# Rows of a table fetched by TensorE: from five sets of five tiles in two PSUM banks to four sets of seven tiles, both columns in one bank, two banks in turn

## The chip, the cores and the metric

The kernel runs on one core of one Trainium2 chip, as one launch. The metric is the device time of a launch in microseconds (us); lower is better. A core has five engines with queues of their own: TensorE (PE, matrix products into PSUM), VectorE (DVE), ScalarE (ACT), GpSimd (POOL, here used to issue indirect DMAs) and SyncE (SP, issues DMAs). PEld is the part of PE that loads the stationary matrix. The engines wait for one another by semaphores.

## The reference, cut to what matters

Four layers of a graph network over 3125 nodes of 128 features and 103125 edges, sorted by target. The part that the change touches lies in the second layer, which gives each edge a weight:

```
feat   = concat(x[src], x[dst])                 # 103125 x 256
h      = gelu(feat @ mlp_w1 + mlp_b1)           # hidden size 64
weight = sigmoid(h @ mlp_w2 + mlp_b2)           # one number for each edge
```

The product splits in two: `x @ mlp_w1` is computed once for every node, as a table p_tab of 3125 rows of 64 numbers for the source (and a second one for the target), and an edge then needs the row of its source. So 103125 rows of 64 floats have to be fetched by index. Gelu, sigmoid and the sums over each target's edges follow.

## The kernel before, in words

**Two ways to fetch.** The edges are cut into 51 chunks of 128 x 16. For 39 of them POOL issues indirect DMAs (L549, `gather`, sixteen of them for one chunk) from p_tab, and SP writes the rows to a list p_flat in DRAM. For the other 12 (PEG, every fourth chunk) TensorE fetches the rows, as a product of a one-hot matrix with the table. Each of these chunks is done in two halves h of 8 columns of 128 edges (24 halves), and a half in four groups i of two columns. In the names that follow, (h, i) is group i of half h.

**A half.** The table lies in SBUF as PT, with 3125 = 5 x 5 x 125 rows: NA = 5 sets of NT = 5 tiles of TP = 125 rows. The five sets stand side by side (5 x 64 = 320 columns of a moving matrix), so that a one-hot of the row inside its set finds five candidates at once; each number is held as two float16 parts (w). ACT has the indices broadcast to TP partitions (`fetch_rows`, L711, RB). DVE compares them with the tile's numbers, one instruction for each of the NT tiles and four columns (`hot_rows`, L1756, into OH). TensorE takes for each group two columns x NT tiles x 2 parts = 20 products with 320 moving columns (`rows_by_hot`, L1083) into the tile `wide`, which is two PSUM banks, one for each column. ACT copies the candidates of set 0 of both columns to PH (`first_rows`, L718), DVE writes those of sets 1 to 4 over them where a mask MK says so (`pick_rows`, L1765, four COPY_PREDICATED), and ACT sends a finished half to p_flat (`put_rows`, L723).

**The order of a group.** `rows_by_hot` waits at its first product for `row_done` of the group before it (L1079), since `wide` is one buffer: TensorE, ACT's copy and DVE's four picks take turns. AHEAD = 4 halves (16 groups) run first, with nothing else on these three engines. The other 20 halves are laid into a loop over k = 0 to 12, two halves in each of k = 0 to 9.

**An iteration k** handles two blocks (a, b) of 128 targets x 64 edges. For each block POOL issues one indirect DMA of 2 MB from p_flat (`slots`, L562), after DVE has freed the buffer (blk_used); DVE adds the target's part (L1695), ACT takes the gelu (L730), DVE multiplies (L1702) and sums (L1706). Then ACT's sigmoid (L734), DVE's `weights` (L1713 to L1720, with a transpose on TensorE, L1094), and eight chunks of products that build the layer's matrix (`pair_chunk`: DVE L1728, TensorE L1053 and L1059, ACT `save_pair` L693 and L702 with DMAs out to strips, and DMAs in from hots, L684). `types` and `take` (DVE L1735, TensorE L1070) prepare a later layer. The order on each engine is written out by hand: on TensorE the first half's four groups stand between the pair chunks 4 to 7 of the iteration before (`even_half`, L1096), and the second half's stand after L1094, between the chunks 0 to 3 (`odd_half`, L1106).

After the loop, the same engines go on with the layer's products (L1166 on); everything there waits for the loop's end.

## Time and profile before

| | |
|---|---|
| median of 3 runs | 2481.88 us (2471.71 to 2483.37) |
| profiled execution, its own time | 2476.67 us |
| its span (first to last instruction) | 2474.9 us |
| busy: PE, DVE, ACT, POOL | 1594.6, 1650.9, 584.2, 734.1 us |
| L1083 on the chain of work that ended last | 9% of the span |
| the 16 groups ahead of the loop | 629.7 to 715.5 us |
| the ten iterations with groups | 723.2 to 1444.3 us |

The last two rows are read from the timeline (the first L1083 and the first L1735; the first L1693 and the one after the last L1765). No engine is busy for more than 67% of the span, so the time is set by waits between engines, stage by stage. A matmul's line counts instructions (xN), and a row of the timeline holds N of them that follow one another. Matmul durations overlap, so the pace is the row's time divided by N.

### The profile page before, as it was taken

The numbers are of one execution on the slowest core, as the hardware profiler recorded it, in microseconds if no ns is written. First come the engines' busy times: TensorE is split into PE (matmuls) and PEld (weight loads), VectorE is DVE, ScalarE is ACT, GpSimd is POOL, SyncE is SP. The second block draws the span as 40 slices with busy tenths as digits, with TensorE's granted clock in tenths as the row PEclk, the third lists the DMA queues.
The fourth block names the chain that finished last, engine by engine and source line by source line (L and its number), as shares of the span: only waits on it lengthen the run. The fifth ranks groups of instructions, "written<-read, shape, count | busy, mean of one in ns | idle before, by whom it ended". The sixth has DMA issues, their size and how long they took to land.

```text
span 2474.9 us, 60149 instructions
## 1 busy us (share of the span) xinstructions
PE 1594.6 (64%) x25730; PEld 1385.4 (56%) x25730; DVE 1650.9 (67%) x2438; ACT 584.2 (24%) x1123; POOL 734.1 (30%) x734
## 2 busy tenths in 40 slices
PE   2216999721545655656565542479967769997699
PEld 2216999721333444544444432368857759997588
DVE  8849999765257888777778876412399974444422
ACT  0102333211012333333333343410000014443000
POOL 0373000003777776667766670000000000000000
PEclk9999999865788778877887765579955559999799
DMA  3015777304346888888888898866577769993676
GB/s 61 7 30 217 291 290 288 154 7 112 89 147 210 296 280 279 301 277 279 289 274 284 281 286 265 315 238 265 213 254 274 276 244 323 316 319 106 221 259 239
DMA packets 162080, 566.59 MB, mean 229 GB/s; under 512 B 42289, under 2 KB 60281, under 8 KB 153467
## 3 DMA queue, kind: packets, MB, share of 16 engines
q1 hardware_dynamic: 81010, 323.06, 35.6%
q10 hardware_dynamic: 54936, 165.81, 20.3%
q0 software_dynamic: 25968, 75.38, 10.1%
q8 instruction: 120, 1.97, 0.3%
q14 instruction: 46, 0.37, 0.0%
HBM read 392.69 MB, written 171.46 MB: 228 GB/s over the span
## 4 chain that ended last, share of the span: by engine, by line
DVE 39%; PE 35%; issue 10%; DMA 7%; ACT 4%; POOL 2%; DVEq 1%; ACTq 1%; SPq 0%; POOLq 0%
PE wide L1083 9%; PE bank L978 7%; PE bank L1026 6%; PE bank L1166 5%; DVE STR L1702 4%; DVE srcE L1706 4%; DVE HW L1410 4%; DVE STR L1765 4%; PE bank L968 3%; DMA strips<-rT 3%; DVE STR L1695 2%; DVE LH L1424 2%; DVE STR L1912 2%; DVE rT L1920 2%; DVE LH L1343 2%
## 5 line engine op out<-in xcount | busy, mean ns | idle before, releaser
L549 POOL DMA_INDIRECT LH<-p_tab,idxA x320 | 318.4, 995 | 478.6 <-DMA p_tab<-STR 381.4
L1083 PE MATMUL wide<-TB,STR 125*128 125x320 f16 x1920 | 345.3, 346 | 171.3 <-DVEq L1768 122.5
L1083 PEld LDWEIGHTS wide<-TB,STR 125*128 125x128 f16 x1920 | 208.6, 112 | 288.0 <-DVEq L1768 116.5
L978 PE MATMUL bank<-TB,STR 128*128 128x128 f32 x2600 | 338.6, 282 | 0.0
L978 PEld LDWEIGHTS bank<-TB,STR 128*128 128x128 f32 x2600 | 306.1, 192 | 0.0
L1410 DVE TENSOR_TENSOR HW<-LH,W 128x1600 f16<-128x1600 f16 x208 | 204.4, 983 | 131.2 <-DMA LH<-hots 108.5
L666 ACT COPY STR<-bank 128x400 f32<-128x400 f32 x416 | 184.4, 495 | 314.3 <-PE bank L968 314.3
L968 PE MATMUL bank<-HW,LH 128*128 128x50 f16 x6656 | 213.5, 187 | 45.8 <-DVE HW L1410 25.7
L968 PEld LDWEIGHTS bank<-HW,LH 128*128 128x128 f16 x6656 | 200.5, 98 | 64.2 <-DVE HW L1410 33.6
L1765 DVE COPY_PREDICATED STR<-AGG,wide 128x128 f32<-128x128 uint8 x384 | 115.0, 299 | 169.0 <-ACT STR L718 155.7
L1184 PE MATMUL bank<-stab,LH 128*128 128x25 bf16 x4992 | 151.3, 182 | 60.6 <-DVE LH L1902 60.6
L1184 PEld LDWEIGHTS bank<-stab,LH 128*128 128x128 f16 x4992 | 141.2, 104 | 70.8 <-issue 46.6
L549 POOL DMA_INDIRECT STR<-p_tab,idxA x160 | 159.4, 996 | 48.7 <-issue 48.1
L1241 DVE TENSOR_TENSOR AGG<-bank,dinv 128x256 f32<-128x256 f32 (+1 forms) x39 | 16.2, 414 | 233.0 <-PE bank L1015 118.5
L1053 PE MATMUL bank<-HW,LH 128*128 128x50 f16 x2240 | 81.2, 195 | 118.0 <-DVE HW L1728 82.3
L549 POOL DMA_INDIRECT AGG<-p_tab,idxA x144 | 142.6, 990 | 43.9 <-issue 43.3
L1166 PE MATMUL bank<-STR,TB 128*128 128x256 f32 x650 | 146.2, 386 | 9.6 <-DVEq L1867 7.2
L1053 PEld LDWEIGHTS bank<-HW,LH 128*128 128x128 f16 x2240 | 76.4, 104 | 126.2 <-DVE HW L1728 63.4
L1166 PEld LDWEIGHTS bank<-STR,TB 128*128 128x128 f32 x650 | 125.0, 194 | 27.0 <-DVEq L1867 7.3
L1425 DVE TENSOR_TENSOR LH<-loP,iotaR 128x2048 f16<-128x2048 f16 x104 | 125.5, 1207 | 0.0
L693 ACT COPY rT<-bank 128x400 f32<-128x400 f32 x208 | 91.9, 494 | 115.9 <-PE bank L1053 59.7
L1702 DVE TENSOR_TENSOR STR<-STR,bank 128x4096 f32<-128x4096 f32 x25 | 110.4, 4416 | 8.3 <-ACT STR L730 6.9
(250 smaller groups left out, 2379.5 us busy)
## 6 DMA issues: line engine op xcount, KB each, us to landing
hots<-LH SPq DMA_DIRECT2D x104, 712.0 KB, 3.1
LH<-hots SPq DMA_DIRECT2D x104, 712.0 KB, 5.2
STR<-lo_dram SPq DMA_DIRECT2D x104, 512.0 KB, 4.4
LH<-hots ACTq DMA_DIRECT2D x70, 712.0 KB
strips<-rT ACTq DMA_DIRECT2D x104, 400.0 KB
STR<-strips SPq DMA_DIRECT2D x13, 3200.0 KB, 10.6
STR<-strips SPq DMA_DIRECT2D x26, 1600.0 KB, 6.7
loP<-hots ACTq DMA_DIRECT2D x34, 712.0 KB
```

The source lines that it names most:

```text
L549: pool.indirect_dma_start(out=PG[j % 4][:, t, :], out_offset=None, in_=p_tab, in_offset=bass.IndirectOffsetOnAxis(ap=idxA[:, c, t:t + 1], ...
L666: m = act.copy(to[:, :, c * CW + j * 8:c * CW + j * 8 + 8], bank[2 * (c % 2) + j][:, 0:8 * B2].rearrange("p (d x) -> p x d", x=B2))
L968: m = pe.matmul(bank[2 * (c % 2) + i // 8][:, (i % 8) * B2:(i % 8 + 1) * B2], LO[c % 4][:, i, :], HW[c % 2][:, i, w, :], start=(w == 0), s ...
L978: return pe.matmul(bank[4 + par][:, q * F:(q + 1) * F], STR[:, par, q, h, :], TB[:, h, :], start=(h == 0), stop=(h == B - 1))
L1026: m = pe.matmul(bank[j % 2][:, 0:2 * P], THL[g][:, h, w, :], STX[:, j % 3, h], start=(h == 0 and w == 0), stop=(h == B - 1 and w == 1))
L1053: m = pe.matmul(bank[d // 8][:, (d % 8) * B2:(d % 8 + 1) * B2], LOg[u][:, d, :], HW[c % 2][:, d, w, :], start=(w == 0), stop=(w == 1))
L1083: m = pe.matmul(wide[:, j, 0:NA * HID], OH[i // 2][:, t, i % 2 * 2 + j, :], PT[:, t, w, :], start=(t == 0 and w == 0), stop=(t == NT - 1 a ...
L1166: m = pe.matmul(bank[k % 2][:, 0:2 * P], TB[:, h, :], S1v[k % 2][:, h], start=(h == 0), stop=False, skip_group_check=True)
L1184: m = pe.matmul(bank[u][:, i * B:(i + 1) * B], LS[u][:, i * P:(i + 1) * P], stab[:, w, :], start=(w == 0), stop=(w == 2))
L1410: v.tensor_tensor(HW[u][:].rearrange("p c w (j t) -> p c w j t", t=2), by_two(HM[i % 4])[:, :, None, :, :].broadcast_to([P, CW, 2, B, 2]), ...
L1702: link(v.tensor_tensor(slots(q), slots(q), bank[5][:, None, 2 * HID:3 * HID].broadcast_to([P, SLOT, HID]), ALU.mult))
L1765: link(v.copy_predicated(PH[h % 2][:, 2 * i:2 * i + 2, :], MK[:, a - 1, h // 2, t:t + 2, None].broadcast_to([P, 2, HID]), wide[:, :, a * H ...
```

## The change

The table is cut another way: NA = 4 sets of NT = 7 tiles of TP = 112 rows (3136 rows, of which 3125 count). Four sets are 256 moving columns, so that both columns of a group fit one PSUM bank (2 x 4 x 64 floats = 512). `wide` becomes a list of two tiles of one bank each, which groups use in turn (i even, i odd), and `rows_by_hot` waits for the group before the last (`row_done` of i - 1 in the count, where it was i). A group now has 2 x 7 x 2 = 28 products of 256 columns, a `hot_rows` seven instructions of 112 x 512, a `pick_rows` three COPY_PREDICATED. OH grows from 1280 to 1792 floats for each of two buffers, and PH, SC (where ACT puts part of a pair chunk), MK and the small index tiles get other places in SBUF.

```
-NA, NT, TP = 5, 5, 125
+NA, NT, TP = 4, 7, 112
...
         SC = [t.bitcast(F16).rearrange("p (x d) -> p x d", d=CW) for t in
-              (aggf[:, 2624:2624 + CW * B], xf[:, 2720:2720 + CW * B])]
-        MK = aggf[:, 3024:3024 + NH * 8].bitcast(U8).rearrange("p (a c t) -> p a c t", a=4, t=GT)
+              (LH[2][:, CW * P:].bitcast(F32), LH[3][:, CW * P:].bitcast(F32))]
+        MK = aggf[:, 3136:3136 + NH * (NA - 1) * 2].bitcast(U8).rearrange("p (a c t) -> p a c t", a=NA - 1, t=GT)
...
-        OH = [stream[0:TP, free + i * 1280:free + (i + 1) * 1280].bitcast(F16).rearrange("p (t c e) -> p t c e", t=NT, c=4)
+        ow = NT * 4 * P // 2
+        OH = [stream[0:TP, free + i * ow:free + (i + 1) * ow].bitcast(F16).rearrange("p (t c e) -> p t c e", t=NT, c=4)
               for i in range(2)]
-        free += 2 * 1280
-        PH = [stream[:, free + 1024 + i * 512:free + 1024 + (i + 1) * 512].rearrange("p (t f) -> p t f", f=HID) for i in range(2)]
+        free += 2 * ow
+        PH = [t.rearrange("p (t f) -> p t f", f=HID) for t in
+              (typE[:].rearrange("p b s -> p (b s)").bitcast(F32)[:, BE * SLOT // 2:BE * SLOT // 2 + 8 * HID],
+               aggf[:, 2624:2624 + 8 * HID])]
...
-        wide = ctx.enter_context(nc.psum_tensor("wide", [P, 2, 512], F32))
-        bank += [wide[:, i, :] for i in range(2)]
+        wide = [ctx.enter_context(nc.psum_tensor(f"wide{i}", [P, 512], F32))[:] for i in range(2)]
+        bank += wide
+        found = [t.rearrange("p (j a f) -> p j a f", j=2, a=NA) for t in wide]
...
-                    act.copy(PH[h % 2][:, 2 * i:2 * i + 2, :], wide[:, :, 0:HID]).then_inc(row_first, 1)
+                    act.copy(PH[h % 2][:, 2 * i:2 * i + 2, :], found[i % 2][:, :, 0, :]).then_inc(row_first, 1)
...
                     if not first:
-                        pe.wait_ge(row_done, h * 4 + i)
+                        pe.wait_ge(row_done, h * 4 + (i - 1))
                     for j in range(2):
                         for t in range(NT):
                             for w in range(2):
-                                m = pe.matmul(wide[:, j, 0:NA * HID], OH[i // 2][:, t, i % 2 * 2 + j, :], PT[:, t, w, :],
+                                m = pe.matmul(wide[i % 2][:, j * NA * HID:(j + 1) * NA * HID], OH[i // 2][:, t, i % 2 * 2 + j, :], PT[:, t, w, :],
                                               start=(t == 0 and w == 0), stop=(t == NT - 1 and w == 1))
...
-                        rows_by_hot(h, i, h == 0 and i == 0)
+                        rows_by_hot(h, i, h == 0 and i < 2)
...
-                                               wide[:, :, a * HID:(a + 1) * HID]))
+                                               found[i % 2][:, :, a, :]))
```

On TensorE, at the start of the 16 groups ahead of the loop, there stands before (one group is two rows; `oh_made` is DVE's one-hot, `row_done` the last pick of a group):

```order
L1125 MATMUL bank4<-ident,STR 96x128 [waits r_in]
L1125 MATMUL bank4<-ident,STR 96x128
L1083 MATMUL wide<-TB,STR 128x320 [waits oh_made,pt_ready]
L1083 MATMUL wide<-TB,STR 128x320 x19
L1083 MATMUL wide<-TB,STR 128x320 [waits row_done]
L1083 MATMUL wide<-TB,STR 128x320 x19
L1083 MATMUL wide<-TB,STR 128x320 [waits row_done,oh_made]
L1083 MATMUL wide<-TB,STR 128x320 x19
```

At the same place on TensorE there stands now (the line is L1087; wide0 and wide1 are the two banks):

```order
L1129 MATMUL bank4<-ident,STR 96x128 [waits r_in]
L1129 MATMUL bank4<-ident,STR 96x128
L1087 MATMUL wide0<-TB,STR 128x256 [waits oh_made,pt_ready]
L1087 MATMUL wide0<-TB,STR 128x256 x27
L1087 MATMUL wide1<-TB,STR 128x256 x28
L1087 MATMUL wide0<-TB,STR 128x256 [waits row_done,oh_made]
L1087 MATMUL wide0<-TB,STR 128x256 x27
```

The second group lost its wait, and every later one waits for picks that are one group older; no other instruction of TensorE has moved between them.

On DVE, at the same place (L1756 makes the one-hot of two groups, L1765 are the picks; `row_first` is ACT's copy), there stands before:

```order
L1756 TENSOR_SCALAR STR<-TB,iota5 125x512 [waits rb_got0,dve_step]
L1756 TENSOR_SCALAR STR<-TB,iota5 125x512 x4
L1765 COPY_PREDICATED STR<-AGG,wide 128x128 [waits row_first]
L1765 COPY_PREDICATED STR<-AGG,wide 128x128 [waits dve_step] x3
L1756 TENSOR_SCALAR STR<-TB,iota5 125x512 [waits dve_step]
L1756 TENSOR_SCALAR STR<-TB,iota5 125x512 x4
```

On DVE there stands now:

```order
L1760 TENSOR_SCALAR STR<-TB,iota5 112x512 [waits rb_got0,dve_step]
L1760 TENSOR_SCALAR STR<-TB,iota5 112x512 x6
L1769 COPY_PREDICATED typE<-AGG,wide0 128x128 [waits row_first]
L1769 COPY_PREDICATED typE<-AGG,wide0 128x128 [waits dve_step] x2
L1760 TENSOR_SCALAR STR<-TB,iota5 112x512 [waits dve_step]
L1760 TENSOR_SCALAR STR<-TB,iota5 112x512 x6
```

DVE's order is as it was, here and in the loop: the one-hot of a half's groups 2 and 3 still comes after the picks of group 0, and the next half's first one-hot after the picks of group 3.

## Rows read from the trace of the kernel before

**Rows 1.** Busy time by stage: stretch, its length, then each engine's busy time:

```profile
core 0: us, PE busy (x) PEld busy (x) DVE busy (x) ACT busy (x) POOL busy (x), PEclk, DMA share, GB/s
629.00:717.00 88.00, 52.52 (x343) 32.93 (x344) 31.98 (x103) 4.26 (x16) 66.67 (x71) 0.92 0.33 94
880.00:951.00 71.00, 41.73 (x641) 31.37 (x640) 56.37 (x82) 25.52 (x45) 51.00 (x52) 0.81 0.86 286
1453.00:1519.00 66.00, 20.57 (x481) 19.26 (x481) 40.87 (x29) 23.20 (x37) 23.10 (x23) 0.53 0.93 270
```

**Rows 2.** Chain of waits, ahead of the loop: start us, us, what:

```profile
629.75 4.72 PE wide L1083 x20
634.49 0.27 ACT STR L718
634.79 0.31 DVE STR L1765
...
636.20 2.90 PE wide L1083 x20
...
650.30 1.80 DVE STR L1756 x5
652.15 5.46 PE wide L1083 x20
...
675.04 4.28 PE wide L1083 x20
...
696.80 2.90 PE wide L1083 x20
...
715.52 0.84 DVE X L1735
```

**Rows 3.** Chain of waits, last layer (256 moving columns, float16):

```profile
2325.80 5.46 PE bank L1026 x50
```

**Rows 4.** Timeline of DVE, first iteration and a steady one; in brackets idle before:

```profile
760.48 1.30 DVE L1765 COPY_PREDICATED STR<-AGG,wide 128x128 f32<-128x128 uint8 x4 [3.77 <-ACT STR L718]
792.74 0.99 DVE L1728 TENSOR_TENSOR HW<-LH,W 128x1600 f16<-128x1600 f16 x1 [3.16 <-DMA LH<-hots]
...
884.50 1.56 DVE L1756 TENSOR_SCALAR STR<-TB,iota 125x512 f16<-125x512 f16 x5
...
904.32 1.31 DVE L1765 COPY_PREDICATED STR<-AGG,wide 128x128 f32<-128x128 uint8 x4 [2.26 <-ACT STR L718]
...
918.69 0.36 DVE L1713 SCALAR_TENSOR_TENSOR wS<-srcE,maskE 128x128 f32<-128x128 f32 x1 [0.87 <-ACT srcE L734]
...
924.80 1.31 DVE L1765 COPY_PREDICATED STR<-AGG,wide 128x128 f32<-128x128 uint8 x4 [1.84 <-ACT STR L718]
...
941.50 1.30 DVE L1765 COPY_PREDICATED STR<-AGG,wide 128x128 f32<-128x128 uint8 x4 [2.60 <-ACT STR L718]
```

**Rows 5.** Timeline of TensorE, the same steady iteration:

```profile
899.01 4.91 PE L1083 MATMUL wide<-TB,STR 125*128 125x320 f16 x20 [7.51 <-DVEq L1768]
...
919.50 4.91 PE L1083 MATMUL wide<-TB,STR 125*128 125x320 f16 x20
...
932.17 2.89 PE L1083 MATMUL wide<-TB,STR 125*128 125x320 f16 x20 [0.54 <-DVEq L1768]
...
938.22 2.88 PE L1083 MATMUL wide<-TB,STR 125*128 125x320 f16 x20
```

**Rows 6.** Timeline of POOL, the 2 MB gathers of the blocks:

```profile
779.10 0.95 POOL L562 DMA_INDIRECT STR<-p_flat,rowI  x1 [0.30 <-issue]
822.88 0.94 POOL L562 DMA_INDIRECT STR<-p_flat,rowI  x1 [0.99 <-DVEq L1707]
...
893.18 0.94 POOL L562 DMA_INDIRECT STR<-p_flat,rowI  x1 [4.74 <-DVEq L1707]
...
964.54 0.94 POOL L562 DMA_INDIRECT STR<-p_flat,rowI  x1 [5.93 <-DVEq L1707]
```

**Rows 7.** Timeline of DVE, the iteration after the last group:

```profile
1507.76 0.99 DVE L1728 TENSOR_TENSOR HW<-loP,W 128x1600 f16<-128x1600 f16 x1 [20.46 <-DMA loP<-hots]
```

More of the change, by code:

```diff
@@ L129, in build @@
         free = 2 * SLOT * HID
-        OH = [stream[0:TP, free + i * 1280:free + (i + 1) * 1280].bitcast(F16).rearrange("p (t c e) -> p t c e", t=NT, c=4)
+        ow = NT * 4 * P // 2
+        OH = [stream[0:TP, free + i * ow:free + (i + 1) * ow].bitcast(F16).rearrange("p (t c e) -> p t c e", t=NT, c=4)
               for i in range(2)]
-        free += 2 * 1280
-        PH = [stream[:, free + 1024 + i * 512:free + 1024 + (i + 1) * 512].rearrange("p (t f) -> p t f", f=HID) for i in range(2)]
+        free += 2 * ow
+        PH = [t.rearrange("p (t f) -> p t f", f=HID) for t in
+              (typE[:].rearrange("p b s -> p (b s)").bitcast(F32)[:, BE * SLOT // 2:BE * SLOT // 2 + 8 * HID],
+               aggf[:, 2624:2624 + 8 * HID])]
         PT = tbf[0:TP, 0:NA * NT * HID].bitcast(F16).rearrange("p (t w n) -> p t w n", t=NT, w=2)
-        RB = [tbf[0:TP, 1600 + i * 512:1600 + (i + 1) * 512].bitcast(F16) for i in range(2)]
+        RB = [tbf[0:TP, NA * NT * HID + i * 512:NA * NT * HID + (i + 1) * 512].bitcast(F16) for i in range(2)]
         psl = stream[0:TP, 4096:4096 + NA * NT * HID]
         PS = psl.rearrange("p (a t f) -> p t a f", a=NA, t=NT)
-        jF, jA, jR = (stream[:, 5696 + i * NH * 8:5696 + (i + 1) * NH * 8] for i in range(3))
-        jT = stream[0:NH * 4, 6400:6400 + P].bitcast(F16).rearrange("p (k e) -> p k e", k=2)
+        jF, jA, jR = (stream[:, 5888 + i * NH * 8:5888 + (i + 1) * NH * 8] for i in range(3))
+        jT = stream[0:NH * 4, 6528:6528 + P].bitcast(F16).rearrange("p (k e) -> p k e", k=2)
         PG = [t.rearrange("p (t f) -> p t f", f=HID) for t in
@@ L416, in rows @@
                 sp.wait_ge(p_stored, 16)
-                sp.dma_start(psl.rearrange("p (m f) -> p m f", f=HID), p_tab[0:N, :].rearrange("(m p) f -> p m f", p=TP)).then_inc(pt_loaded, 16)
+                sp.dma_start(psl.rearrange("p (m f) -> p m f", f=HID), p_tab[0:NA * NT * TP, :].rearrange("(m p) f -> p m f", p=TP)).then_inc(pt_loaded, 16)
                 sp.wait_ge(x_final, 1)
```

## The prediction, made before the changed kernel was run

> **What bounds the kernel now.** I read the busy time by stage first [rows 1]. In the stretch ahead of the loop TensorE is busy for 52.5 of 88 us and VectorE for 32.0, together nearly the whole: they take turns. In a steady iteration VectorE is busy for 56.4 of 71 us and TensorE for 41.7, so VectorE is the nearest to a bound, with some 15 us of waits and gaps; the DMA engines are at 0.86. Then the chain of waits: ahead of the loop [rows 2] a group goes product, copy, four picks, next product, one after another: 2.90 us of product, then 0.28 of copy, four picks of 0.31 with gaps of 0.02, 4.7 us in all, and every fourth time also 1.80 us of one-hots. In the loop I looked at which waits of VectorE are for a group [rows 4]: 2.26, 1.84 and 2.60 us stand for five such waits in an iteration (the other two lie between 1 and 2.2). The timeline of TensorE says why [rows 5]: the product at 899.01 began after 7.51 us of idleness, released by the picks (L1768), though its one-hots were long there; in the second half the products follow one another from 919.50 to 941.10, with only 0.54 us before the one at 932.17 that is due to the picks. So the one buffer costs 2.26 us in the first half of an iteration, and 0.54 us in the second, where TensorE itself is the bound.
>
> **The change part by part.** Pace of the products: 320 columns take 2.90 us / 20 = 0.145 us at the full clock and 5.46 / 20 = 0.273 at the half clock [rows 2]. 256 columns of float16 at full clock take 5.46 us / 50 = 0.109 us [rows 3]; at half clock 0.273 x 256 / 320 = 0.218. A group of 28 is then 28 x 0.109 = 3.06 us back to back, 3.2 us to the last result (the end of a row adds some 0.15), against 2.90; all at half clock 6.1 against 5.46. The 112 rows in place of 125 change nothing that a row shows; bounds 0 to -10% (112 / 125) on the products, value 0.
>
> VectorE: a pick is 0.333 us with its gap [rows 2], one fewer for each of 96 groups: -0.33. A one-hot takes 1.56 / 5 = 0.31 us [rows 4], two more for each of 48 calls: +0.62 at a place. For 112 partitions instead of 125 I take the same duration (bounds 0 to -10%). ScalarE's copy keeps its 128 x 128 elements: 0.
>
> *Ahead of the loop.* Before: 629.75 to 715.52 = 85.8 us [rows 2]. Of this 1.82 + 2.56 + 1.38 = 5.8 us are heads of halves at half clock (4.72, 5.46, 4.28 against 2.90). After, counted from the head of a half at full clock: groups 0 and 1 run back to back; the copy and picks of group 0 end at 3.2 + 0.3 + 1.0 = 4.5; the one-hots for groups 2 and 3 need 7 x 0.31 = 2.2 and end at 6.8 with gaps; group 2 runs to 10.1, group 3 (it needs the picks of group 1, long done) to 13.2; copy and picks to 14.6; one-hots of the next half to 17.0. Three halves of 17.0 and one of 14.6 make 65.6; the first one-hots are 0.62 longer; heads at half clock as now in three of four, 1.8 + 3.05 + 1.5 = 6.3. Sum 72.5, gain 13. Bounds: all four heads at half clock 12.2 (gain 7), none (gain 20).
>
> *A steady iteration* is 964.54 - 893.18 = 71.4 us [rows 6]. First half: the 2.26 us go; what is late next there is ScalarE's gelu, which stands ahead of the copy, and VectorE's own work of about the same length, so I leave 0.1 to 0.2 of the wait. Four picks give 4 x 0.33 = 1.3. Of the three calls for one-hots two are on VectorE's path, 1.2; the third lies beside ScalarE's sigmoid, whose 0.87 us wait [rows 4] covers its 0.62. First half: -2.1 - 1.3 + 1.2 = -2.2. Second half, on TensorE's path: three groups at full clock +0.33 each, the head group (4.91 now, partly at half clock) between 3.2 and 6.1, value as now; the 0.54 goes; the last pick gives 0.33. Sum +1.0 - 0.54 - 0.33 = +0.1, bounds -1.6 and +1.3. An iteration: -2.1, bounds -3.8 to -0.9. Nine of them: -19. The first iteration has 3.77 us in the place of 2.26 [rows 4]: -3.6. The stretch of iterations without groups has nothing of the change; it moves as a whole.
>
> *What the earlier start meets.* POOL did not wait for VectorE before 822.88, and then 0.99 us [rows 6]: until there it runs without pause, and its gathers don't come earlier with the loop. In a steady iteration it waits 4.74 us [rows 6], so it needs 71.4 - 4.7 = 66.7, against 69.3 of the new iteration. It is then some 16 us behind its present place in the loop at the first iterations, and catches up 2.6 us in each, six iterations long. Its 2 MB gathers so fall later into the iteration, toward the four pair chunks of the second half, where the transfers of the chunks are. Two rows show what such a meeting costs: 3.16 us at 792.74, 13 us after a gather was issued at 779.10 [rows 4, 6], and 20.46 us at 1507.76 [rows 7]. Price 0 to 3.2 for each of six iterations, 0 to 19; value 5. Buffers that moved (PH, SC, MK) add no semaphore on any engine: 0.
>
> Sum: -13 - 19 - 3.6 + 5 = -31 us against the profiled execution's own 2476.7: 2446. Its span is 1.8 us less and it lies 5.2 below the median of the runs; I take that as spread (they go from 2471.7 to 2483.4) and forecast 2447.
>
> **A rule that speaks against it.** TensorE's granted clock is a mean of 0.92 ahead of the loop and 0.81 in the steady iteration [rows 1]: the product after 7.51 us of idleness took 4.91 us, those that followed others 2.88 [rows 5]. The Trainium skill, TensorE: Matmul & The Clock Gate, section "A second HAM failure mode: psum-queue depth-cycling", tells of a kernel whose cycling through PSUM banks let the engine pause so often that its clock swung between the two levels. By it, the second half's groups would go at half clock, the third rival below; by the rows the pauses become fewer, as two groups in a row need no pause. The second half of an iteration, in which products follow one another, shows full speed now.
>
> **The rivals.**
> 1. *Transfers or POOL take the gain of the loop back.* For: DMA share 0.86, which becomes 0.89 at 69.3 us, and 0.93 in the stretch where VectorE waits 20 us [rows 1, 7]; POOL has 2.6 us to spare. Against: in the steady iterations no wait of VectorE of rows 4 is for a DMA. Price: 19 us for six iterations instead of 5, 2460; if all nine give back their 2.1, 2476.7 - 13 - 3.6 = 2460. Chance 0.16, time 2460.
> 2. *The gain is hidden anyway*: the loop's end comes earlier, but the pair chunks after it wait longer for their transfers, as the 20.46 us [rows 7] did. To leave no change they would have to wait for 31 us more. Against: that stretch begins in the same state, with the same bytes. Chance 0.07, time 2472.
> 3. *Slower*: TensorE's clock stays at its half level in the second half of the iteration, where TensorE is the bound. Each of the three groups that now take 2.9 us takes 6.1: +9.6 instead of +1.0, an iteration +6.5, nine +58, less 13 and 3.6: 2518. It decides from two of the three groups on: one costs 2.9 more, 9 x 0.8 = 7 us against 17 gained; two 9 x 3.7 = 33. For: heads of halves at half clock [rows 2, 5]. The rule above speaks for it too. Against: the mean clock of rows 1 and the full-clock groups of rows 5. Chance 0.04.
> 4. *No second buffer in effect*: the groups still take turns, since VectorE's queue is in order and the one-hots of groups 2 and 3 stand behind the picks of group 0. For groups 2 this holds in the stretch ahead of the loop and is in the sum; for groups 1 and 3 nothing holds it. All turns kept would cost 96 x 0.3 on the products and save 96 x 0.33, no change. Chance 0.02.
>
> **How the numbers follow.** The forecast has 0.71. Its own range: gains ahead of the loop 7 to 20, loop 9 x 0.9 to 9 x 3.0 with the first 3, give-back 0 to 12: 2426 to 2460. With rival 1 and the edge of rival 2 the range is 2426 to 2468. A measurement of this kernel can tell about 0.5% (12 us) from no change. Faster by more: the forecast and rival 1, 0.71 + 0.16 = 0.87; within: rivals 2 and 4, 0.09; slower: 0.04.
>
> **What would show it.** Ahead of the loop the groups 0 and 1 of a half follow without idleness, the stretch is some 72 us, and the wait before group 2 is for the one-hots (or a few tenths). In the loop VectorE's wait before the third pick of the first half is near 0, the iteration about 69 us, and a group at full clock 3.1 to 3.2 us. POOL's waits for VectorE become 2 us or less. Wrong would be: an iteration of 71 us or more with VectorE waiting for hots or ScalarE for strips (rival 1), a longer wait than 20 us at the end of the groups (rival 2), groups of 6 us between others (rival 3).

## The result, and the profile after

The changed kernel takes 2441.47 us (median of 4 runs, 2440.65 to 2445.31), beside 2481.62 us for the kernel before: ratio 0.9849, 95% interval 0.9822 to 0.9877. The forecast was 2447 us. The span of the profiled execution went from 2474.9 to 2438.9 us, 36.0 us less. By stage, from the start times in VectorE's timeline (an iteration runs from the copy ahead of its first add, L1697, before L1693, to the next one):

| stage | before, us | after, us | gained |
|---|---|---|---|
| up to the first one-hot | 627.9 | 618.1 | 9.8 |
| the 16 groups ahead of the loop | 87.6 | 77.8 | 9.8 |
| up to the first iteration | 7.7 | 7.8 | -0.1 |
| ten iterations with groups | 721.1 | 704.1 | 17.0 |
| up to the next layer's first product (L1170) | 189.0 | 191.4 | -2.4 |
| the rest | 841.6 | 839.8 | 1.8 |

All lines have moved by 4. TensorE's busy time has grown by 22 us, 17 of them in the products by one-hot (345.3 us before), but its idle time in front of these fell from 171.3 to 53.9 us (page, section 5: line, engine, shape, count; busy us, mean ns; idle before):

```profile
L1087 PE MATMUL wide<-TB,STR 112*128 112x256 f16 x2688 | 362.0, 301 | 53.9 <-DVE STR L1760 45.7
```

So the kernel became faster with more work on TensorE; what it saves are waits. The busy time by stage, with columns as in [rows 1], of the 16 groups, a steady iteration, the stretch after the last group, and four steady iterations together:

```profile
619.00:697.00 78.00, 60.61 (x453) 48.41 (x454) 31.44 (x103) 4.25 (x16) 59.04 (x63) 0.84 0.29 76
1130.90:1199.70 68.80, 44.29 (x705) 38.32 (x705) 56.56 (x82) 25.80 (x45) 48.56 (x50) 0.78 0.88 296
1407.70:1470.00 62.30, 18.37 (x433) 17.15 (x433) 44.56 (x31) 20.92 (x30) 32.40 (x33) 0.53 0.95 280
1061.30:1339.10 277.80, 176.07 (x2820) 152.45 (x2820) 226.30 (x324) 103.20 (x180) 200.07 (x203) 0.80 0.89 292
```

Against [rows 1]: ahead of the loop TensorE and VectorE are busy for 92 us in a stretch of 78, so they overlap; before they shared 84.5 of 88. In an iteration VectorE's busy time is unchanged (56.5 us), and the iteration has shrunk around it: 277.8 / 4 = 69.45 us.

The chain of waits ahead of the loop, start and us, from the first half's one-hots on (the answer to [rows 2]):

```profile
618.07 2.08 DVE STR L1760 x7
...
620.28 6.15 PE wide L1087 x28
...
626.45 0.27 ACT typE L722
...
627.87 2.26 DVE STR L1760 x7
...
630.17 6.30 PE wide L1087 x56
...
637.99 2.12 DVE STR L1760 x7
...
640.15 4.90 PE wide L1087 x28
```

Two groups (x56) now run in one go in 6.30 us, and on the chain there is one copy with its picks for two groups. A half takes 637.99 - 618.07 = 19.9 us. Of that the head group's half clock is 6.15 - 3.22 = 2.9: the half without it is 17.0, the figure of the forecast.

TensorE's groups in a steady iteration (the answer to [rows 5]), then VectorE's picks (to [rows 4], idle before in brackets) and POOL's 2 MB gathers (to [rows 6]):

```profile
1138.80 4.74 PE L1087 MATMUL wide<-TB,STR 112*128 112x256 f16 x28
1145.84 3.22 PE L1087 MATMUL wide<-TB,STR 112*128 112x256 f16 x28
...
1162.12 5.02 PE L1087 MATMUL wide<-TB,STR 112*128 112x256 f16 x28
1176.56 4.65 PE L1087 MATMUL wide<-TB,STR 112*128 112x256 f16 x28
1184.32 3.22 PE L1087 MATMUL wide<-TB,STR 112*128 112x256 f16 x28
```

```profile
1157.88 0.96 DVE L1769 COPY_PREDICATED typE<-AGG,wide 128x128 f32<-128x128 uint8 x3
...
1162.05 0.97 DVE L1769 COPY_PREDICATED typE<-AGG,wide 128x128 f32<-128x128 uint8 x3
...
1181.60 0.97 DVE L1769 COPY_PREDICATED AGG<-AGG,wide 128x128 f32<-128x128 uint8 x3 [1.71 <-ACT AGG L722]
...
1187.88 0.98 DVE L1769 COPY_PREDICATED AGG<-AGG,wide 128x128 f32<-128x128 uint8 x3 [2.31 <-ACT AGG L722]
...
1198.57 0.96 DVE L1769 COPY_PREDICATED AGG<-AGG,wide 128x128 f32<-128x128 uint8 x3 [3.23 <-ACT AGG L722]
```

```profile
975.14 0.94 POOL L566 DMA_INDIRECT STR<-p_flat,rowI  x1 [0.30 <-issue]
...
1084.22 0.95 POOL L566 DMA_INDIRECT STR<-p_flat,rowI  x1 [2.24 <-DVEq L1711]
...
1153.47 0.94 POOL L566 DMA_INDIRECT STR<-p_flat,rowI  x1 [5.61 <-DVEq L1711]
```

The picks at 1157.88 and 1162.05, those of the first half's groups 1 and 2, have no wait in front: the 2.26 us are gone. A group at full clock takes 3.22 us. In the second half VectorE still waits for every group, now up to 3.23 us: from 1176.56 us to the end of the last group TensorE pauses there only twice, for 0.66 us each. From the start of an iteration to L1717 (the end of its first half; L1713 before) it is 45.2 us in place of 47.2, the mean of four each; the second half went from 24.5 to 24.4. POOL waits for VectorE for the first time at 1084.22, where before it did at 822.88: until then it runs without pause. Its second gather of 2 MB is issued at 716.0 us, as before (716.1), though the loop begins 19.6 us earlier.

From the second iteration on one is long, the fourth, 74.2 us from 916.7 on; before, none was (70.3 to 72.4 us). The first iteration went from 78.0 to 73.0 us, but its waits are not the same ones. Before, 6.66 us were for a list that `types` reads, and 3.16 for hots [rows 4]; the wait for the last pick was 2.65 us:

```profile
736.03 0.75 DVE L1735 TENSOR_SCALAR X<-X,lowP 128x2048 bf16<-128x2048 bf16 x1 [6.66 <-DMA X<-tl_dram]
```

Now the list costs 1.40 us and hots nothing, and the last pick waits long:

```profile
775.51 0.97 DVE L1769 COPY_PREDICATED AGG<-AGG,wide 128x128 f32<-128x128 uint8 x3 [7.06 <-ACT AGG L722]
```

After the last group the first long wait for hots is 12.79 us, in place of the 20.46 of [rows 7], and a second one of 13.96 us comes later:

```profile
1463.51 0.99 DVE L1732 TENSOR_TENSOR HW<-loP,W 128x1600 f16<-128x1600 f16 x1 [12.79 <-DMA loP<-hots]
...
1568.61 0.99 DVE L1732 TENSOR_TENSOR HW<-loP,W 128x1600 f16<-128x1600 f16 x1 [13.96 <-DMA loP<-hots]
```

Before, that second one was shorter:

```profile
1601.26 0.99 DVE L1728 TENSOR_TENSOR HW<-loP,W 128x1600 f16<-128x1600 f16 x1 [9.89 <-DMA loP<-hots]
```

### The profile page after: what moved, and what is told of

Read it like the earlier page. It is cut to its first block, busy times and chain, and to the rows that moved or that the text cites. A ratio compares the mean times of both kernels' runs of the same rounds, so it can differ in the third digit from the quotient of the medians.

```text
span 2438.9 us, 61664 instructions
## 1 busy us (share of the span) xinstructions
PE 1616.2 (66%) x26498; PEld 1465.1 (60%) x26498; DVE 1651.4 (68%) x2435; ACT 583.4 (24%) x1123; POOL 729.3 (30%) x734
## 3 DMA queue, kind: packets, MB, share of 16 engines
q10 hardware_dynamic: 54888, 165.17, 20.2%
## 4 chain that ended last, share of the span: by engine, by line
DVE 39%; PE 33%; issue 10%; DMA 10%; ACT 4%; POOL 2%; DVEq 1%; ACTq 1%; SPq 0%; POOLq 0%
PE bank L982 7%; PE wide L1087 6%; PE bank L1030 6%; PE bank L1170 5%; DVE STR L1706 4%; DVE srcE L1710 4%; DVE HW L1414 4%; PE bank L972 4%; DMA strips<-rT 3%; DVE STR L1699 2%; DVE STR L1760 2%; DVE LH L1428 2%; DVE STR L1916 2%; DMA LH<-hots 2%; DVE rT L1924 2%
## 5 line engine op out<-in xcount | busy, mean ns | idle before, releaser
L1087 PE MATMUL wide<-TB,STR 112*128 112x256 f16 x2688 | 362.0, 301 | 53.9 <-DVE STR L1760 45.7
L1087 PEld LDWEIGHTS wide<-TB,STR 112*128 112x128 f16 x2688 | 284.1, 108 | 113.6 <-DVE STR L1760 25.9
L972 PE MATMUL bank<-HW,LH 128*128 128x50 f16 x6656 | 213.4, 187 | 45.1 <-DVE HW L1414 24.9
L1188 PEld LDWEIGHTS bank<-stab,LH 128*128 128x128 f16 x4992 | 141.2, 104 | 70.7 <-issue 46.6
L1057 PEld LDWEIGHTS bank<-HW,LH 128*128 128x128 f16 x2240 | 78.9, 106 | 166.4 <-DVE HW L1732 97.0
L1170 PE MATMUL bank<-STR,TB 128*128 128x256 f32 x650 | 146.1, 386 | 9.7 <-DVEq L1871 7.2
L1170 PEld LDWEIGHTS bank<-STR,TB 128*128 128x128 f32 x650 | 125.2, 194 | 26.9 <-DVEq L1871 7.3
L1769 DVE COPY_PREDICATED AGG<-AGG,wide 128x128 f32<-128x128 uint8 x144 | 43.3, 301 | 118.9 <-ACT AGG L722 113.2
L1760 DVE TENSOR_SCALAR STR<-TB,iota 112x512 f16<-112x512 f16 x336 | 104.4, 380 | 22.5 <-DMA TB<-r_rows 15.4
```

What stands on the lines that cost most here:

```text
L972: m = pe.matmul(bank[2 * (c % 2) + i // 8][:, (i % 8) * B2:(i % 8 + 1) * B2], LO[c % 4][:, i, :], HW[c % 2][:, i, w, :], start=(w == 0), s ...
L1057: m = pe.matmul(bank[d // 8][:, (d % 8) * B2:(d % 8 + 1) * B2], LOg[u][:, d, :], HW[c % 2][:, d, w, :], start=(w == 0), stop=(w == 1))
L1087: m = pe.matmul(wide[i % 2][:, j * NA * HID:(j + 1) * NA * HID], OH[i // 2][:, t, i % 2 * 2 + j, :], PT[:, t, w, :], start=(t == 0 and w = ...
L1170: m = pe.matmul(bank[k % 2][:, 0:2 * P], TB[:, h, :], S1v[k % 2][:, h], start=(h == 0), stop=False, skip_group_check=True)
L1188: m = pe.matmul(bank[u][:, i * B:(i + 1) * B], LS[u][:, i * P:(i + 1) * P], stab[:, w, :], start=(w == 0), stop=(w == 2))
L1760: m = v.tensor_scalar(OH[j][:, t].rearrange("p c e -> p (c e)"), RB[h % 2][:, j * 4 * P:(j + 1) * 4 * P], iota5[0:TP, t:t + 1], None, ALU. ...
```

## Experiments

Three questions: where the 9.8 us ahead of the first one-hot come from, whether the second buffer is what shortens the rest, and what the long iteration and POOL's backlog cost. Each ratio is against the kernel before, on the same chip.

**1. 128 rows in the kernel before.**

```
-NA, NT, TP = 5, 5, 125
+NA, NT, TP = 5, 5, 128
...
-p_tab[0:N, :]
+p_tab[0:NA * NT * TP, :]
```

> The kernel before with tiles of 128 rows in place of 125 (5 sets of 5 tiles of 128), nothing else: same products, one-hots, picks, one buffer. Theory (the number of partitions that the table's load and the index broadcast cover sets how soon the first one-hots start: 125 before, 112 after): they start near 618 us as in the changed kernel, not 627.9, all later stretches keep their lengths, total -9 to -10 us, 2472. Rival (the earlier start of the changed kernel comes from the moved buffers or from chance): start 628, total within 2 us of before.

Measured: 2466.98 us, ratio 0.9955 (0.9939 to 0.9971), 11.7 us less than the kernel before beside it where 9 to 10 were expected. The first one-hot begins at 619.9 us, 8.0 earlier, with one buffer as before. The table's load was issued at 593.7 us there, at 592.1 in the kernel before and at 591.9 in the change; counted from it, the first one-hot comes after 26.2, 35.8 and 26.2 us. So it is the number of partitions that moved it, by 9.6 us, and the change has such an edit in it (125 to 112). The kernel before, by stretch (columns as in [rows 1]; the last two are the DMA share and GB/s), right after SP issued the table's load and the store of x_spill (1600 KB that are put aside in DRAM):

```profile
594.50:597.00 2.50, 0.00 (x0) 0.00 (x0) 2.33 (x17) 0.00 (x0) 1.89 (x3) 0.50 0.50 109
597.00:600.00 3.00, 0.66 (x2) 0.23 (x2) 1.37 (x5) 0.00 (x0) 2.39 (x3) 0.50 0.53 115
```

The changed kernel, and then this one, in the same place:

```profile
594.20:597.70 3.50, 0.00 (x0) 0.00 (x0) 3.19 (x19) 0.00 (x0) 2.59 (x4) 0.50 1.28 300
```

```profile
596.00:600.00 4.00, 0.00 (x0) 0.00 (x0) 3.69 (x21) 0.00 (x0) 3.09 (x4) 0.50 1.25 332
```

While 125 rows are loaded, 109 GB/s move, and the share is 0.50; with 112 or 128 rows it is 300 and more. (The share adds up packets that overlap, so that it can pass 1.) VectorE feels it twice, before the change: it waits for the table, and then for the broadcast of the first indices.

```profile
603.11 1.16 DVE L1781 CAST TB<-STR 125x1600 f16<-125x1600 f32 x1 [4.60 <-DMA STR<-p_tab]
...
627.87 1.73 DVE L1756 TENSOR_SCALAR STR<-TB,iota 125x512 f16<-125x512 f16 x5 [19.52 <-DMA TB<-r_rows]
```

After the change the first wait is gone, and the second is 4.1 us shorter:

```profile
597.78 1.23 DVE L1785 CAST TB<-STR 112x1792 f16<-112x1792 f32 x1
...
618.07 2.07 DVE L1760 TENSOR_SCALAR STR<-TB,iota 112x512 f16<-112x512 f16 x7 [15.44 <-DMA TB<-r_rows]
```

SP's store of r_rows (the row numbers that the broadcast reads) is issued at 601.71 in place of 606.78: 5.1 us. From there to the first one-hot it is 16.4 in place of 21.1: 4.7 us. Together they are the 9.8. How much of the 4.7 us is the broadcast's own is not shown, since two loads of 512 KB go ahead of it from ScalarE's queue. The Trainium skill, DMA: Bandwidth & Descriptors, section "Why a DMA increments its semaphore by 16 and not by 1", has the rule: a DMA of this kind is spread over the largest number of engines up to 16 that divides the slowest dimension of both its sides. By it 125 rows go over 5 engines, 112 and 128 over 16. The trace agrees in kind: all transfers of that stretch together move 300 / 109 = 2.8 times as much (an estimate by the rule, for the load alone: 16 / 5 = 3.2); how many engines took part it doesn't show.

**2. The change with turns kept.** Both banks stay, and each group waits for the picks of the one before it.

```
-pe.wait_ge(row_done, h * 4 + (i - 1))
+pe.wait_ge(row_done, h * 4 + i)
...
-rows_by_hot(h, i, h == 0 and i < 2)
+rows_by_hot(h, i, h == 0 and i == 0)
```

> The changed kernel, but a group waits for the picks of the group just before it, as in the kernel before; two banks, 4 sets of 7 tiles and the rest stay. Theory (the second buffer is what saves in groups and loop): the start stays 9.8 us early, the 16 groups need 88 to 96 us (78.0 changed, 87.7 before), a steady iteration 71.5 to 72.5 us, total 2472 to 2484. Rival (fewer picks and narrower products save it): 16 groups 78 to 82, iteration 69 to 70, total 2441 to 2450.

Measured: 2484.57 us, ratio 1.0029 (1.0016 to 1.0042). The first one-hot still begins early (618.6), but the 16 groups take 92.9 us and a steady iteration 71.4 to 72.4. TensorE's timeline has a wait for the picks (L1772) before each group:

```profile
627.26 3.23 PE L1087 MATMUL wide<-TB,STR 112*128 112x256 f16 x28 [1.42 <-DVEq L1772]
631.99 3.22 PE L1087 MATMUL wide<-TB,STR 112*128 112x256 f16 x28 [1.50 <-DVEq L1772]
```

So the new shape (4 sets of 7 tiles) by itself eats up the gain of the start and more; the permission to run one group ahead is worth 39 to 45 us (ratio 1.0029 against 0.987 and 0.9849, the two measurements of the change, which were not taken beside this run).

**3. One-hots made early.** Ahead of the loop, each pair of one-hots is made one half in advance, so that no group waits for one.

```
+hot_rows(0, 0)
+hot_rows(0, 1)
 for h in range(AHEAD):
     for i in range(4):
...
+        pick_rows(h, i)
+        if i % 2 and h + 1 < AHEAD:
+            hot_rows(h + 1, i // 2)
```

> The changed kernel with the one-hots of the next half made after the picks of groups 1 and 3 of this half in the 16 groups ahead of the loop, so that TensorE has no pause at the head of a half. Theory (POOL's first 2 MB gather, issued at 694.7 and landing some 11 us later, is the next bound there): the 16 groups shrink from 78 to 56 to 62 us, but the first add of a block still starts at 705 to 707, and the total moves by 0 to -5 us, 2437 to 2442. Rival (the 16 groups are the bound): the loop starts 16 to 20 us earlier and the total is 2422 to 2427.

Measured: 2444.36 us, ratio 0.987 (0.9849 to 0.9891), no gain over the change, though the 16 groups end at 673.9 us in place of 695.9. The first add stands where it stood, with a wait in front for POOL's first 2 MB gather:

```profile
681.65 0.23 DVE L1697 COPY bank<-AGG 128x64 f32<-128x64 f32 x1
704.41 4.42 DVE L1699 TENSOR_TENSOR STR<-STR,bank 128x4096 f32<-128x4096 f32 x1 [22.54 <-DMA STR<-p_flat,rowI]
```

With POOL's order as it is, the change has thus taken ahead of the loop nearly all that can be had there: its own add waits 1.6 us for the same gather. The run also shows TensorE with the two banks in turn and no wait between the 16 groups. Only the first group, behind a pause of 21.75 us, is slow (6.13 us, granted clock 0.50, the lower of its two levels); the others follow at 3.1 us each, at the full clock (timeline, then busy times with columns as in [rows 1]):

```profile
620.49 52.08 PE L1087 MATMUL wide<-TB,STR 112*128 112x256 f16 x448 [21.75 <-DVE STR L1760]
```

```profile
626.50:672.50 46.00, 46.00 (x421) 41.01 (x419) 25.91 (x87) 3.98 (x15) 34.75 (x37) 1.00 0.28 83
```

**4. A later loop.** Sixteen operations of VectorE (16.4 us, a maximum of a tile with itself) stand ahead of the changed kernel's loop, to give POOL its lead back.

```
+for r in range(16):
+    tt(HWf[r % 2], HWf[r % 2], HWf[r % 2], ALU.max)
 for k in range(PB):
```

> The changed kernel with 16 needless VectorE instructions (some 16 us) between the 16 groups and the loop, so that POOL is no further behind the loop than it was before. Theory (POOL being behind makes its 2 MB gathers meet the pair chunks and costs the first iterations 5 to 9 us over the later 69.2): the iterations are 69 to 70 us from the second on, and the total rises by 7 to 11 us only, 2448 to 2453. Rival (the first iterations are longer for another reason): iterations as now (70.5, 69.6, 74.2, 70.4), total +15 to +17, 2456 to 2459.

Measured: 2454.28 us, ratio 0.9903 (0.9885 to 0.992). The loop begins 15.2 us later and ends 12.8 later; one iteration still takes 75.4 us, again the fourth. That falls between what the two theories wanted, and it decides little: POOL's second gather came at 722.6 in place of 716.0, so it was pushed back too.

**5. A group moved up.** The first group of the second half goes ahead of the weights.

On TensorE it moves from odd_half to the end of even_half, on VectorE its one-hots move from behind sig_ask to ahead of scale(b).

```
+if gathers:
+    rows_by_hot(h + 1, 0)
...
-if gathers:
-    rows_by_hot(h, 0)
...
+hot_rows(h + 1, 0)
...
-if more:
-    hot_rows(h + 1, 0)
```

> The changed kernel with the first group of the next half moved up: TensorE computes it ahead of the weights of the iteration's end, and VectorE makes its one-hots ahead of the scale of the block. Theory (what is left of an iteration is VectorE's own 56 us and waits that change their place, so a group moved up only exchanges one wait for another): a steady iteration stays between 68.5 and 70.5 us (69.3 now), the time within 8 us of the changed kernel's 2441. Rival (the head of the second half, which runs partly at half clock, is on the path): an iteration loses 1.5 to 2.5 us, 15 to 25 us in ten, 2416 to 2426.

Measured: 2451.48 us, ratio 0.9894 (0.9878 to 0.9911); the changed kernel on the same chip: 2444.97 us, ratio 0.987 (0.9854 to 0.9887). Steady iterations take 69.8 to 71.1 us. The rival is out: to move the head of the second half gains nothing. One thing that takes the gain back is in TensorE's timeline: the pause ahead of the weights stays (8.07 us), and now it is the pair chunks' products behind it that run at half clock (granted 0.50 from 1186.8 to 1194.0 us). The same 32 products in this run, and then in the change, behind the group:

```profile
1189.51 1.51 PE L1057 MATMUL bank<-HW,LH 128*128 128x50 f16 x32 [2.27 <-DVE HW L1732]
```

```profile
1181.04 0.98 PE L1057 MATMUL bank<-HW,LH 128*128 128x50 f16 x32
```

> The changed kernel again, on the same chip as the three others, so that they can be compared with it: 2438 to 2445 us.

**6. Half a gather.** The 2 MB gather that falls into the long iteration becomes 1 MB.

```
-out=GB[b % 2]
+out=GB[b % 2][:, 0:SLOT * HID // (2 if b == 9 else 1)]
```

> The changed kernel, in which the gather of one block (the tenth, the one that was issued at 975.1 us, 58 us into the long iteration of 74.2 us) fetches only the first half of each row, 1 MB for 2 MB: the rest of that block is left out of the computation. Theory (the long iteration is made by this transfer, which holds up the chunk's strips, for which ScalarE waits 3.5 us ahead of the copy for the last pick): that iteration becomes 69.5 to 71.5 us and no other one longer, the time 3 to 5 us less. Second theory (the transfer only has to fall somewhere in the range of 53 to 58 us): this iteration becomes shorter and the next one, whose gather then comes 52 us in, becomes 73 to 75: no change of the total. Rival (the long iteration is not from the gather): it stays at 74 and the time stays.

Measured: 2443.58 us, ratio 0.9875 (0.9856 to 0.9895), within the interval of the changed kernel beside it (2444.97 us). That iteration takes 72.9 us in place of 74.1. In the changed kernel VectorE's last pick there waits long, since ScalarE in front of it waits for the strips to be stored:

```profile
989.79 0.96 DVE L1769 COPY_PREDICATED AGG<-AGG,wide 128x128 f32<-128x128 uint8 x3 [6.54 <-ACT AGG L722]
```

```profile
988.14 0.49 ACT L706 CAST LH<-bank 128x400 f16<-128x400 f32 x1 [3.54 <-DMA strips<-LH]
```

With half of the gather this wait is 4.50 us:

```profile
990.36 0.96 DVE L1769 COPY_PREDICATED AGG<-AGG,wide 128x128 f32<-128x128 uint8 x3 [4.50 <-ACT AGG L722]
```

A steady iteration has 3.23 there. With half the bytes, some 2 of the 3.3 us go, in one execution each (the gather was also issued at 55.6 us of the iteration in place of 58.4); the iteration gains 1.2 us of it, and the total shows nothing.

**7 to 11. POOL's order.** In the change, a block's gather is issued 16 to 32 instructions after the last chunk that it needs. Run 7 is run 3 with the first block's gather put ahead of chunks 4 and 5. The others issue every gather t instructions into the chunk that follows:

```
 for t in range(GT):
+    while t == 5 and asked and min(2 * asked[0] + 4, GC) <= c:
+        slots(asked.pop(0))
     pool.indirect_dma_start(...
...
-for b in range(B):
...
+asked = list(range(B))
+for c in PLG:
...
+    gather(c)
```

Run 8 has t = 5 and the early one-hots of run 3, run 9 has t = 5 alone; runs 10 and 11 are the same two with t = 12. K10 in the texts below is the end of the ten iterations.

> Two edits of the changed kernel: the one-hots ahead of the loop are made one half early, as in the run before with that edit (its groups ended 22 us earlier and the loop then waited for the first 2 MB gather of POOL), and POOL issues that first gather ahead of the gathers of chunks 4 and 5, so some 20 to 30 us earlier. Theory (POOL's order was what held the loop's start): the first add comes at 680 to 686 us in place of 705, and the loop's end 7 to 20 us earlier: all of the 20 cannot be kept, since POOL runs without pause until 1084 us and waits only 22.9 us in all ahead of 1444 us; the time 2421 to 2434. Rival (POOL is behind all through): the later iterations wait for their gathers by what the first has gained, K10 stays at 1405 to 1410 and the time at 2438 to 2444.

> The changed kernel with its one-hots ahead of the loop made one half early, and with POOL's order changed all through: the 2 MB gather of a block is issued five instructions after the last chunk that it needs, in place of 16 to 32 instructions (20 to 41 us) later; nothing is left out or added. Theory (the loop cannot begin earlier than POOL's gathers for blocks 0, 1 and 2 allow, and with this order they come at about 661, 702 and 724 us in place of 695, 716 and 758): the first add at 682 to 686, the first iteration below 76 us, the others 68.5 to 70.5 with at most one longer one, K10 at 1380 to 1392, the time 2412 to 2428. Rival (POOL is short by its number of gathers, not by their order): K10 at 1403 to 1412 as before, the time 2436 to 2446.

> The changed kernel with POOL's order alone as in the other run of this call: the one-hots stay where the change has them. Theory (either edit alone waits for the other): the loop begins where it did, 704 us, the total moves by no more than the 2 us that the first add waited and the one long iteration, 2434 to 2444; the odd blocks' gathers then come 15 us earlier, so that the one of 53 to 58 us into an iteration is that of iteration 1, and the long iteration is that one (73 to 77 us), not the fourth. Rival (the order of POOL is the whole gain): as the run with both, 2412 to 2428.

> As the run with both edits (one-hots ahead of the loop made early, POOL's 2 MB gather issued soon after the last chunk that it needs), but twelve instructions after that chunk in place of five. In that run POOL waited 94 us in all at these gathers between 682 and 1444 us, most of it for the chunk's own way to DRAM, 2.4 to 7.8 us each time; seven more instructions are 8.75 us. Theory (POOL loses its 2.6 us of slack an iteration to these waits, and the loop then goes at POOL's pace): without them the first gathers come at about 670, 714 and 735 us, the first iteration takes 80 to 84 us with a wait for block 1, the later ones 68.5 to 71 with at most one of 73 to 77; K10 at 1392 to 1402, the time 2424 to 2437. Rival (an early 2 MB gather costs the loop by where its transfer falls, not by POOL's waits): iterations of 74 to 80 us stay, the time 2455 to 2475.

> The changed kernel with POOL's order alone, at twelve instructions, its one-hots where the change has them. In the run with both, no iteration after the first was longer than 70.7 us, and its odd blocks' gathers came 95 to 65 us into an iteration, never 53 to 58. Theory (the long iteration is that of a gather in that range; the earlier start needs both edits): the loop begins at 704 us, the first iteration takes 68 to 73, the third and later odd gathers come 74 to 66 us in and no iteration is longer than 71.5, so K10 at 1398 to 1404 and the time 2431 to 2438: 4 to 10 us less than the changed kernel, and the rest of the gain of the other run (8 to 12 us) belongs to the start. Rival (the order alone is the gain): 2423 to 2429. Other rival (the long iteration is not from the gather's place): one iteration of 73 to 77, K10 at 1406 to 1411, 2438 to 2445.

| run | us | ratio (95%) | loop begins, ends | longest iterations after the first |
|---|---|---|---|---|
| changed kernel, run beside 5 to 7 | 2444.97 | 0.987 (0.9854 to 0.9887) | 704.3, 1411.9 | 74.1, 73.1 |
| 7: first block's gather first, one-hots early | 2448.43 | 0.9888 (0.9872 to 0.9905) | 682.1, 1414.9 | 76.4 |
| 8: t = 5, one-hots early | 2470.22 | 0.9964 (0.995 to 0.9978) | 682.3, 1422.3 | 80.6, 78.9 |
| 9: t = 5 | 2476.68 | 0.9993 (0.9983 to 1.0003) | 703.6, 1429.8 | 78.5, 78.4 |
| 10: t = 12, one-hots early | 2426.14 | 0.9794 (0.978 to 0.9807) | 681.3, 1393.8 | 70.7 |
| 11: t = 12 | 2431.08 | 0.9804 (0.9785 to 0.9822) | 703.9, 1401.0 | 71.4 |

Run 7 began early and lost it in the first iteration (101 us), in which VectorE waited 28.3 us for the second block's gather: its rival held in kind (the time is 4 us above its band), and the loop even ended 3 us later than in the kernel beside it. Runs 8 and 9 came out 24 and 33 us above the highest of the bands written for them. POOL is in order, and after five instructions the chunk's way to DRAM isn't done: it waits at the gather, and then all later gathers are late. (SP had issued the chunk's store 3 to 9 us before each of these gathers; in run 10 it is 9 to 15 us.) The waits of run 8 between 682 and 1444 us (engine and line <- what it waited for: us in total, times, longest; "issue" where no releaser was found, and up to 0.3 us of it is usual):

```profile
POOL STR L568 <- issue: 60.6, 14, 7.9
...
DVE STR L1699 <- DMA STR<-p_flat,rowI: 48.3, 9, 11.2
...
POOL STR L568 <- DMA p_flat<-AGG: 31.6, 6, 7.4
```

Run 10, seven instructions later, has 8.3 us of these in place of 92.2, and waits for VectorE instead:

```profile
POOL STR L568 <- DVEq L1711: 29.7, 6, 5.6
POOL STR L568 <- issue: 5.8, 15, 0.9
POOL STR L568 <- DMA p_flat<-AGG: 2.5, 1, 2.5
```

Its result lies in the band written for it, and it beats both kernels: 2426.1 us, 15 less than the change. Of what is left, VectorE's wait for the second block's gather in the first iteration is the longest single one:

```profile
719.72 4.42 DVE L1699 TENSOR_TENSOR STR<-STR,bank 128x4096 f32<-128x4096 f32 x1 [17.47 <-DMA STR<-p_flat,rowI]
```

Run 11 tells the two edits apart: the order alone ends the loop 6.7 us earlier than in the change's first profile, with no long iteration; the early one-hots, worth nothing by themselves (run 3), then bring 7.2 us more at the loop's end, in one execution each. The medians of runs 10 and 11 are 4.9 us apart, but they are from two chips and the intervals of their ratios overlap, so that this second gain is likely and not shown.

**The long iteration.** POOL, ahead of its place or behind it, issues the gather for the second block of the next iteration at another point of each iteration, until that settles at 44 us. In the change and in runs 1 to 7 there is a long iteration, 72.9 to 78.7 us, where this point first lies below 58.5 us: change and run 3 58.4, run 1 54.2, run 2 55.1, run 4 53.6, run 5 56.1, run 6 55.6, run 7 54.2 (58.8 one iteration earlier, in runs 4 and 7, did no harm). In runs 10 and 11 it is never below 64.5, and no iteration after the first is longer than 71.4 us. The first iteration shows the same with the gather for the first block of the second: in the change it is issued at 54.6 us and the iteration takes 73.0 us; in runs 4, 9 and 11 it is issued at 45.6, 25.2 and 29.4 and the iteration takes 68.0, 67.9 and 68.2. So a long iteration goes with where a gather falls, which run 6 alone did not show. In the kernel before, a gather comes at 55.9 us of the first iteration, but of that iteration's waits only the 3.16 us for hots stand behind it; the 6.66 us for the list ended 43 us ahead of it. Two later iterations of 74.2 us (run 2) and 73.1 (the change beside runs 5 to 7), at 45.1 and 49.2, are not explained by this, and why the steady 44 us are harmless is open.

## Why the prediction was right

**Which wait goes.** Right, by run 2: without the permission to run ahead, nothing is left of the gain. The steady iteration: forecast -2.1, of it -2.2 in the first half and +0.1 in the second; measured 71.5 to 69.2 (mean of the last four), with -2.0 and -0.1 by halves. A group took 3.22 us (3.1 to 3.2), and one-hots and picks had the durations of the rows of before.

**Ahead of the loop.** Forecast -13 with bounds 7 to 20, measured -9.8. The term that was mis-sized is the heads of halves at half clock. I took 6.3 us "as now in three of four"; all four had it: 6.14, 4.89, 5.74 and 6.16 us, each less 3.22, are 10.1. With these the sum would have given 76.3; on its count, from the place of the first product before (1.9 us behind the first one-hot), 75.9 were measured.

**"The 112 rows in place of 125 change nothing that a row shows: value 0".** This step failed. I looked for the rows' price in the products and one-hots, on TensorE and VectorE, and not in the transfers that have the same 112 or 125 partitions: the table's load and the broadcast of indices. They give the 9.8 us ahead of the first one-hot; run 1, with 128 rows, has 9.6 from the table's load on. A row was there to start from: VectorE's waits of 4.60 and 19.52 us for these two transfers, which the argument didn't read since it began at 629.

**What the earlier start meets.** The mechanism was right: POOL's first gathers came no earlier, it runs without pause for six iterations, and it catches up as forecast. It was further behind than I had reckoned (24.6 us after the first iteration for 16), since the earlier start of the one-hots was not in the sum. The price was of the right size: the second to the sixth iteration took 8.3 us more than the pace of the last four (0.1 before), 5.0 of them in the fourth, where I had put 5 for all. The first iteration became 5.0 us shorter, where -3.6 was forecast, and this is luck in part. The wait that I had named went from 3.77 to 0.92 us; but the list's wait (6.66 to 1.40) and that for hots (3.16 to nothing), which were not in the sum, went too, and a gather at 54.6 us made the wait for the last pick 4.4 us longer. All ten iterations: forecast -3.6 - 19 + 5 = -17.6, measured -5.0 - 20.2 + 8.2 = -17.0.

**The end.** The stretch after the loop became 2.4 us longer, and the rest of the span 1.8 us shorter; both were 0 in the sum.

So the sum, -31 against -36, is right in part because errors have opposite signs: 9.8 not seen, and 3.2 too much ahead of the loop; the loop's three terms are off by -1.4, -1.2 and +3.2, the end by 0.7. The measured 2441 lies in the forecast's own range (2426 to 2460), whose upper end was added up wrongly: the least gains (7, 9 x 0.9 and 3) less a give-back of 12 leave 6 us, which is 2471 and not 2460.

**The rivals.** 1 (transfers or POOL take the loop's gain): no, 8 us went back where it asked for 19; but run 3 shows that POOL is the next bound ahead of the loop. 2 (hidden by the stretch behind): no, its two longest waits for hots were 20.46 and 9.89 us and are 12.79 and 13.96. 3 (half clock in the second half): no. Ahead of the loop the mean granted clock did fall, from 0.92 to 0.84, as the heads of all four halves, each behind a pause, ran slow (three of four before). But over four steady iterations it is 0.80 (0.80 before too, from 1086.1 to 1372.9 us), and groups that follow others take 3.22 us, the full clock. In run 3, without the pauses, it is 1.00 with the two banks in turn. What the Trainium skill's page TensorE: Matmul & The Clock Gate, section "A second HAM failure mode: psum-queue depth-cycling", tells of cycling through PSUM banks is thus not seen here. 4 (no buffer in effect): no; run 2 is what that would have been, and there the turns in the new shape cost more than the "no change" of its sum: the 16 groups take 92.9 us in place of 87.6.

## What to carry to other kernels

When a shape is changed, look up every transfer that has it, not only the arithmetic: a partition count of 125 in place of 112 or 128 cost 9.6 us here, in two waits for transfers. When a stage becomes shorter, find the next engine that must be ready at its end (here POOL's in-order queue) before shortening it further: the same edit gave nothing (run 3), and ended the loop 7 us earlier once POOL's order was mended (run 10 beside run 11). A wait put into an in-order queue has to stand far enough behind what it waits for: five instructions cost 92 us of waits, twelve 8.

## What had not been expected of the hardware

While a load of 125 partitions ran, the DMA engines moved 109 GB/s, and with one of 112 some 300, at nearly the same bytes (781 and 784 KB) and with the same store of 1600 KB issued behind it. The products behind TensorE's pause of 8 to 9 us ahead of the weights began at half clock whichever they were: a group in the change (4.65 us), and the pair chunks' products once the group was moved away (run 5, 1.51 us for 0.98). A 2 MB gather costs an iteration some 3 to 7 us or nothing, by where in it the gather is issued; the range that cost was 53.6 to 58.4 us in the profiled executions here, and with half its bytes the long iteration was only 1.2 us shorter.
